# One predicated copy of 1024 columns for two token tiles, and the gate logits and masks of the next batch made in the output stage

## What was changed

Two things are changed. First, the values of two token tiles for one expert are taken together: TensorE fills two neighbouring banks (3 + 3 matmuls), signals once, and one predicated copy of 128x1024 takes the place of two of 128x512; expert 0 is one ScalarE copy of 1024 columns. The four banks now hold two pairs, and a pair of banks is free again only when the whole pair was picked. Second, the gate logits, masks and gate leave the start of the batch: for the first batch they stand in the setup, for the others in the output stage of the batch before. The logits follow output step 30, in bank 2, and the transposes of the output, which use that bank, wait until the maxima were read. VectorE makes the masks before the last addition of the batch, and the gate after it. The three ScalarE copies of the upper parts of head 0 move in between the first value steps.

```diff
-PICKS = [sum(e > 0 for _, e in VALUE_ORDER[:n]) for n in range(T * E + 1)]
+TP = T // 2
+PICKS = [sum(m % E > 0 for m in range(n)) for n in range(TP * E + 1)]
...
+        v_rows = v_sb[:, :, :, :].rearrange("p t h k -> p (t h) k")
...
-        def value_slot(n):
-            return bank((n + 1) % 4)
+        def value_pair(tp):
+            return v_rows[:, 2 * tp * H:(2 * tp + 2) * H, 0:K]
...
# GpSimd, times the gate
-                    done = PICKS[VALUE_ORDER.index((t, E - 1)) + 1]
+                    done = PICKS[(t // 2 + 1) * E]
...
# ScalarE
+            def gate_exp():
+                act.wait_ge(top_ready, upto(top_ready, 1))
+                nc.scalar.activation(gate[:], top[:], ACT.Exp, scale=-1.0).then_inc(topexp_ready, 1)
...
-                upper_parts(0, 0)
-                act.wait_ge(top_ready, upto(top_ready, 1))
-                nc.scalar.activation(gate[:], top[:], ACT.Exp, scale=-1.0).then_inc(topexp_ready, 1)
-                upper_parts(0, 1)
-                upper_parts(0, 2)
-                act.wait_ge(out_stored, upto(out_stored, 0))
                 for n, (t, e) in enumerate(VALUE_ORDER):
-                    if e == 0:
-
-                        act.wait_ge(val_ps, upto(val_ps, n + 1))
-                        nc.scalar.activation(v_sb[:, t, :, 0:K], tiles(value_slot(n), K), ACT.Copy).then_inc(val_first, 1)
+                    if e == 0 and n % 2:
+
+                        tp = t // 2
+                        if tp == 2:
+                            act.wait_ge(out_stored, upto(out_stored, 0))
+                        act.wait_ge(val_ps, upto(val_ps, n // 2 + 1))
+                        nc.scalar.activation(value_pair(tp), tiles(bank(n % 4 - 1, 2), K), ACT.Copy).then_inc(val_first, 1)
                     if n in PROJECTED:
                         projected(PROJECTED[n])
+                    if n in (1, 3, 4):
+                        upper_parts(0, (1, 3, 4).index(n))
...
                 nc.scalar.activation(yT, bank(0, 2), ACT.Copy, scale=gb_sb[:]).then_inc(yT_ready, 1)
+                if not last:
+                    upto.ahead = 1
+                    gate_exp()
+                    upto.ahead = 0
...
# VectorE
-            def batch(b, last):
-
+            def experts_chosen():
                 dve.wait_ge(logit_ps, upto(logit_ps, 1))
-                link(v.tensor_scalar(lg[:], tiles(bank(0), E), SATURATED, None, ALU.min))
+                link(v.tensor_scalar(lg[:], tiles(bank(2), E), SATURATED, None, ALU.min))
                 v.tensor_reduce(top[:], lg[:], AX.X, ALU.max).then_inc(top_ready, 1)
                 dve.wait_ge(top_ready, upto(top_ready, 1))
                 link(v.tensor_tensor(eq[:], lg[:], top[:].unsqueeze(2).broadcast_to([128, T * H, E]), ALU.is_equal))
...
                 link(v.tensor_tensor(mask[:], eq[:], best[:].unsqueeze(2).broadcast_to([128, T * H, E]), ALU.is_equal))
+
+            def gate_values():
                 dve.wait_ge(topexp_ready, upto(topexp_ready, 1))
                 link(v.tensor_scalar(gate[:], gate[:], 1.0, None, ALU.add))
                 v.reciprocal(gate[:], gate[:]).then_inc(gate_ready, 1)
+
+            def batch(b, last):
...
                 for n, (t, e) in enumerate(VALUE_ORDER):
-                    if e == 1:
-                        dve.wait_ge(val_first, upto(val_first, t + 1))
-                    elif e:
-                        dve.wait_ge(val_picked, upto(val_picked, PICKS[n - 1]))
-                    if e:
-                        dve.wait_ge(val_ps, upto(val_ps, n + 1))
+                    m, tp = n // 2, t // 2
+                    if e and n % 2:
+                        if e == 1:
+                            dve.wait_ge(val_first, upto(val_first, tp + 1))
+                        else:
+                            dve.wait_ge(val_picked, upto(val_picked, PICKS[m]))
+                        dve.wait_ge(val_ps, upto(val_ps, m + 1))
                         dve.sem_inc(wait_carried, 1)
-                        pick = mask[:, t * H:(t + 1) * H, e:e + 1].bitcast(u32).broadcast_to([128, H, K])
-                        v.copy_predicated(v_sb[:, t, :, 0:K], pick, tiles(value_slot(n), K)).then_inc(val_picked, 1)
+                        pick = mask[:, 2 * tp * H:(2 * tp + 2) * H, e:e + 1].bitcast(u32).broadcast_to([128, 2 * H, K])
+                        v.copy_predicated(value_pair(tp), pick, tiles(bank(n % 4 - 1, 2), K)).then_inc(val_picked, 1)
...
                 if not last:
                     upto.ahead = 1
                     lower_h2()
+                    experts_chosen()
                     upto.ahead = 0
                 dve.wait_ge(y_ps, upto(y_ps, 1))
                 dve.wait_ge(x1_kept, upto(x1_kept, 1))
                 v.tensor_tensor(out_sb, x1_sb[:], tiles(bank(2, 2)), ALU.add).then_inc(out_ready, 1)
+                if not last:
+                    upto.ahead = 1
+                    gate_values()
+                    upto.ahead = 0
...
# TensorE
+            def logits():
+                pe.wait_ge(h2T_ready, upto(h2T_ready, 1))
+                for t in range(T):
+                    for q in range(0, 128, 64):
+                        last = mm(bank(2)[q:q + 64, t * H * E:(t + 1) * H * E], h2T[:, t * 128 + q:t * 128 + q + 64],
+                                  wg_sb[:], start=True, stop=True)
+                last.then_inc(logit_ps, 1)
...
-                for t in range(T):
-                    for q in range(0, 128, 64):
-                        last = mm(bank(0)[q:q + 64, t * H * E:(t + 1) * H * E], h2T[:, t * 128 + q:t * 128 + q + 64],
-                                  wg_sb[:], start=True, stop=True)
-                last.then_inc(logit_ps, 1)
                 for n, (t, e) in enumerate(VALUE_ORDER):
-                    if n == 1:
+                    if n == 2:
                         pe.wait_ge(out_ready, upto(out_ready, 0))
-                    if n == 3:
                         pe.wait_ge(top_ready, upto(top_ready, 1))
-                    if n >= 4:
-                        t4, e4 = VALUE_ORDER[n - 4]
-                        if e4:
-                            pe.wait_ge(val_picked, upto(val_picked, PICKS[n - 3]))
+                    if n >= 4 and n % 2 == 0:
+                        tp2, e2 = divmod(n // 2 - 2, E)
+                        if e2:
+                            pe.wait_ge(val_picked, upto(val_picked, PICKS[n // 2 - 1]))
                         else:
-                            pe.wait_ge(val_first, upto(val_first, t4 + 1))
+                            pe.wait_ge(val_first, upto(val_first, tp2 + 1))
...
-                    mm(value_slot(n), hi, v_hi[:, e, :], start=True, stop=False)
-                    mm(value_slot(n), hi, v_lo[:, e, :], start=False, stop=False)
-                    mm(value_slot(n), lo, v_hi[:, e, :], start=False, stop=True).then_inc(val_ps, 1)
+                    mm(bank(n % 4), hi, v_hi[:, e, :], start=True, stop=False)
+                    mm(bank(n % 4), hi, v_lo[:, e, :], start=False, stop=False)
+                    last = mm(bank(n % 4), lo, v_hi[:, e, :], start=False, stop=True)
+                    if n % 2:
+                        last.then_inc(val_ps, 1)
...
                 between = {0: h_turned, 2: keys, 5: queries, 9: keys_values, 11: rotated,
-                           13: rotated_back, 16: attended, 18: conv_turned, 26: x1_turned}
+                           13: rotated_back, 16: attended, 18: conv_turned, 26: x1_turned, 30: logits}
...
                 pe.wait_ge(yT_ready, upto(yT_ready, 1))
+                if not last_batch:
+                    upto.ahead = 1
+                    pe.wait_ge(top_ready, upto(top_ready, 1))
+                    upto.ahead = 0
                 transpose_tiles(2, lambda t: yT[:, t * 128:(t + 1) * 128], y_ps)
...
# setup of the first batch
+            experts_chosen()      # VectorE, after lower_h2(); then gate_values()
+            gate_exp()            # ScalarE, after modulated_2()
+            logits()              # TensorE, after x1_turned()
```

More of the change, by code:

```diff
@@ L156, in adaln_block @@
         proj_ready = sem("proj_ready", 2 * HP)
-        val_ps = sem("val_ps", T * E)
-        val_first = sem("val_first", T)
-        val_picked = sem("val_picked", T * (E - 1))
+        val_ps = sem("val_ps", TP * E)
+        val_first = sem("val_first", TP)
+        val_picked = sem("val_picked", TP * (E - 1))
         val_ready = sem("val_ready", T)
@@ L1116, in batch @@
                         max_row(VALUES_ROW[n])
-                pe.wait_ge(val_picked, upto(val_picked, T * (E - 1)))
-                pe.wait_ge(val_first, upto(val_first, T))
+                pe.wait_ge(val_picked, upto(val_picked, TP * (E - 1)))
+                pe.wait_ge(val_first, upto(val_first, TP))
                 pe.wait_ge(max_ready, upto(max_ready, 2 * T))
```

## What the kernel has to compute

```python
# b, n, d = 4, 1024, 128; HEADS, DIM_HEAD, EXPERTS = 8, 64, 8
x = x + ga * attn_ref(layernorm(x) * (1 + ca) + sa)
h = layernorm(x) * (1 + cb) + sb

q = (h @ w_q).reshape(b, n, HEADS, DIM_HEAD).transpose(0, 2, 1, 3)
k = (h @ w_k).reshape(b, n, HEADS, DIM_HEAD).transpose(0, 2, 1, 3)
gates = sigmoid((h @ w_gate).reshape(b, n, HEADS, EXPERTS).transpose(0, 2, 1, 3))
sel = argmax(gates, axis=-1)
gm = one_hot(sel, EXPERTS) * gates
values = einsum('bhne,ehdk,bnd->bhnk', gm, value_experts, h)
sim = einsum('bhid,bhjd->bhij', q * SCALE, k)            # causal mask, softmax
out = einsum('bhij,bhjk->bhik', attn, values)
out = einsum('bhne,ehkd,bhnk->bhnd', gm, output_experts, out)
x = x + gb * out.sum(axis=1)
```

## Where the time went without the edit

| what | before |
|---|---|
| time, median of 3 (lowest to highest) | 1082.56 us (1080.99 to 1082.7) |
| time of the profiled execution | 1079.94 us |
| its span | 1078.1 us |
| TensorE matmul busy | 1019.8 us (95%) |
| VectorE busy | 725.9 us (67%) |
| ScalarE busy | 422.9 us (39%) |
| GpSimd busy | 153.7 us (14%) |
| TensorE on the chain of work that ended last | 84% |
| VectorE on that chain | 6% |
| predicated copies (L758), 224 of 512 columns | 154.1 us, 689 to 759 ns each |
| gate logits of the second batch (L1090), 32 matmuls | 316.60 to 317.75 us |
| masks of the second batch, first to last VectorE instruction | 317.80 to 322.21 us |
| gate of the second batch done | 323.13 us |
| value stage of the second batch | 317.7 to about 379 us |

### One profiled run, no edit

The page is one execution under the profiler, slowest core; times in us unless marked ns, Lnnn a source line. Parts: engine busy times, 40 slices in busy tenths (PEclk is TensorE's granted clock), DMA queues, the critical chain, the costliest instruction groups (busy, mean ns, idle before and its releaser), DMA issues.

```text
span 1078.1 us, 23261 instructions
## 1 busy us (share of the span) xinstructions
PE 1019.8 (95%) x8672; PEld 710.7 (66%) x8672; DVE 725.9 (67%) x1244; ACT 422.9 (39%) x534; POOL 153.7 (14%) x94
## 2 busy tenths in 40 slices
PE   6499899999999989999999989999999998999997
PEld 5377678864457768875546767887554776877543
DVE  4689756647748966656786886665665897664564
ACT  3252355443133245545124316545331523554320
POOL 2602311100000231100000131110000022110000
PEclk9699999999989999999999999999999999999999
DMA  6200000000200000000020000000020000000000
GB/s 250 98 1 1 2 2 3 2 2 1 98 22 2 1 2 2 2 3 2 1 98 23 1 1 2 2 3 2 1 78 1 20 1 2 2 2 3 2 0 20
DMA packets 11394, 20.49 MB, mean 19 GB/s; under 512 B 1297, under 2 KB 9874, under 8 KB 10514
## 3 DMA queue, kind: packets, MB, share of 16 engines
q1 hardware_dynamic: 11138, 18.54, 4.8%
q10 hardware_dynamic: 144, 0.39, 0.1%
HBM read 14.60 MB, written 4.19 MB: 17 GB/s over the span
## 4 chain that ended last, share of the span: by engine, by line
PE 84%; DVE 6%; issue 4%; ACT 3%; POOL 1%; DMA 1%; DVEq 0%; ACTq 0%; SPq 0%; POOLq 0%
PE PS L1181 19%; PE PS L1060 15%; PE PS L1083 13%; PE PS L1026 7%; PE PS L1108 5%; PE PS L1110 5%; PE PS L1109 5%; PE PS L911 4%; PE PS L999 3%; PE PS L1155 2%; PE PS L1069 1%; PE PS L1033 1%; DVE v_sb L758 1%; DVE m L726 1%; POOL v_lo L387 1%
## 5 line engine op out<-in xcount | busy, mean ns | idle before, releaser
L556 ACT ACTIVATE p_sb<-PS 128x1024 f32<-128x1024 f32 (+7 forms) x256 | 155.3, 648 | 237.5 <-PE PS L1069 236.9
L1181 PE MATMUL PS<-qk,o_w 128*128 128x512 f32 x512 | 237.7, 609 | 0.4 <-DVE o_sb L779 0.4
L726 DVE TENSOR_REDUCE m<-PS 128x1 f32<-128x640 f32 (+7 forms) x256 | 183.8, 749 | 67.1 <-PE PS L1033 66.8
L825 DVE SCALAR_TENSOR_TENSOR qk<-PS,cst,qk 128x1024 f32<-128x1024 f32 x128 | 159.3, 1279 | 67.1 <-PE PS L1155 48.7
L1083 PE MATMUL PS<-v_sb,p_sb 128*64 128x65 f32 x4608 | 166.7, 225 | 0.0
L1181 PEld LDWEIGHTS PS<-qk,o_w 128*128 128x128 f32 x512 | 94.2, 193 | 109.3 <-issue 102.6
L758 DVE COPY_PREDICATED v_sb<-p_sb,PS 128x512 f32<-128x512 uint32 x224 | 154.1, 737 | 12.2 <-PE PS L1110 11.8
L1083 PEld LDWEIGHTS PS<-v_sb,p_sb 128*64 128x64 f32 x4608 | 146.2, 138 | 16.8 <-issue 2.4
L1060 PE MATMUL PS<-q_hl,k_hh 128*128 128x512 f32 (+3 forms) x384 | 126.4, 383 | 10.2 <-DVE v_sb L758 5.6
L399 POOL TENSOR_TENSOR k_l<-qk,k_hh 64x1024 fp32r<-64x1024 f32 x32 | 75.9, 2372 | 234.9 <-PE PS L1069 233.6
L1108 PE MATMUL PS<-v_hi,h_hi 128*128 128x512 f32 x256 | 107.8, 421 | 0.4
(11 more groups left out here) (146 smaller groups left out, 1077.3 us busy)
## 6 DMA issues: line engine op xcount, KB each, us to landing
v_lo<-v_lower SPq DMA_DIRECT2D x3, 2048.0 KB, 7.9
x_sb<-x SPq DMA_DIRECT2D x4, 512.0 KB, 4.6
qk<-v_exp SPq DMA_DIRECT2D x1, 2048.0 KB, 10.6
o_w<-o_exp SPq DMA_DIRECT2D x1, 2048.0 KB, 15.8
v_lower<-v_lo SPq DMA_DIRECT2D x1, 2048.0 KB, 6.2
out<-v_sb SPq DMA_DIRECT2D x4, 512.0 KB, 3.0
qk<-consts SPq DMA_DIRECT2D x1, 640.0 KB, 9.2
q_hm<-mrow SPq DMA_DIRECT2D x32, 4.0 KB
```

The lines of the kernel that those rows point to most:

```text
L556: nc.scalar.activation(p_sb[:, h % 2, P_AT[j]:P_AT[j + 1]], src, ACT.Exp, scale=SCALE).then_inc(prob_ready, 1)
L726: v.tensor_reduce(m8[:, h % 2, t:t + 1], max_slot(h, t)[:, 0:128 * (t + 1)], AX.X, ALU.max).then_inc(max_ready, 1)
L825: v.scalar_tensor_tensor(z[:, n % 4, :], bank(4, 2), const("expert_of")[:, c:c + 1], oT[:, h % 4, :], ALU.is_equal, ALU.mult).then_inc(z_r ...
L1181: last = mm(bank(i), o_w[:, n, :], z[:, n % 4, i * 512:(i + 1) * 512], start=n == 0, stop=n == H * EC - 1)
```

## Expected

TensorE was taken to bound the value stage, with VectorE nearly level. Gains of 1.5 + 1.5 + 2.5 less 0.9 and 3 gave about 1.6 to 2 us: 1080.5 us predicted, range 1074.5 to 1087.

## Timing with the edit

The kernel now needs 1.0% more time.

The changed kernel takes 1091.28 us (median of 4, 1089.28 to 1097.65) against 1081.78 us before (median of 4): the ratio is 1.0102, with a 95% interval of 1.0071 to 1.0133. It is slower by about 11 us by the ratio (0.0102 x 1081.78), by 9.5 us between the two medians, where a gain of 2 us was forecast. The profiled execution took 1092.41 us, its span is 1090.5 us.

What follows compares the result with a forecast made beforehand.

Steps and rivals of the forecast that it cites:

- this term of 3 us: Value stage: two pairs cut TensorE's lead, stalling it about 0.3 us where no maximum or projection lies between; 3 us lost.
- The rival in the forecast: Value stage: TensorE stalls 0.3 us and more behind each long reduction, about 14 us, time about 1091 us; slower given 0.27.
- A copy of 1024 columns takes about 1.25 us against 1.4 to 1.5 for two: VectorE's value copies: one long copy replaces two, some 20 us less VectorE work, but off the path.
- The backlog before the transpose of the maxima shrinks: Before the maxima's transpose: VectorE's backlog shrinks with the cheaper copy and masks gone, some 2.5 of 4.5 us.
- The last copy holds the scores back longer: Before the scores: the last copy is half a microsecond longer but meets less backlog; 5.6 us becomes about 6.5.
- The pause of 0.51 us at the start of each looped batch goes: Batch start: masks no longer hold back first copies, about 1.5 us over three batches; setup 1.5 us with its first pause.
- The masks did fit under the projections: Output stage: the moved masks fit under the projections, and logits cost TensorE the same there; no cost was counted.

Runs made afterwards that it cites:

- the reduction behind the copy: Against the changed kernel, score maxima inside a pair (even steps) come one step later, so VectorE copies the pair first and reduces after; 1108.52 us, ratio 1.0233.

## Afterwards

### Why the prediction was wrong

The forecast was 1080.5 us, a gain of 2 us (its terms add up to 1.6); the time was 1091.28 us, outside the range of 1074.5 to 1087.

**The main cause.** From value step 10 to the first score matmul each batch takes 55.2 to 55.4 us instead of 51.6: 14.9 us over four batches, more than the whole loss. By the start times of the steps in the two traces, 12.5 us of this lie between the steps and 2.3 us at the end of the stages. Inside the steps TensorE's weight loads waited 43 times for a copy of VectorE, 12.6 us in all, and before not once; at the end the scores waited 7.9 us instead of 5.6. The cause is the pairing of the banks at both ends. A bank pair goes to VectorE only when its second bank is full, and comes back only when both are copied, so one copy of 1.33 us, the signals and any reduction that VectorE is in must fit within the 1.40 us that TensorE spends on the other pair, plus the few tenths of a maximum. For every third pair (43 of 128) it did not fit, and the wait was 0.29 us on average (12.6 / 43).

**What shows it.** With only the logits and masks moved, and values by single banks, the kernel took as long as before (ratio 1.0006, 0.9982 to 1.0030), so the loss is in the pairs. With pairs but two copies of 512 columns for each, the loss stayed (1.0115): not the long instruction. With pairs of different tiles in turns, so that no copy waits for the one before, it stayed too (1.0100): not the dependence between copies. With every step signalled and copied by itself and only TensorE's release kept in pairs, it was gone (1.0009, 0.9988 to 1.0029; 51.8 to 52.0 us). With the signal in pairs but the release bank by bank, about half of it was gone (1.0054, 1.0035 to 1.0072; 53.3 to 53.5 us), and with it all the waits for copies inside the steps. Either half taken away removes most of these waits or all; it takes both together to make them, and the late signal costs about half of the loss by itself, as all of VectorE's work starts later.

**The step that failed.** The prediction had this mechanism: it set a pair's 1.4 us on TensorE against about 1.7 us for copying one and both signals, and a stall of 0.3 us where nothing lay between. It took such places to be rare and put 3 us for all four batches, as much as 10 stalls of 0.3 us. What failed is this term of 3 us: the steps became 12.5 us longer, with 43 waits. A single stall was sized rightly. At step 62 no maximum, projection or other work lies between. The last matmul of its bank pair starts at 378.64 us, the copy 0.54 us later, and TensorE goes on 0.06 us after the end of the copy. Without the wait it would have gone on at 380.26 (380.03 + 0.23), 0.31 us earlier.

```profile
378.64 0.39 PE L1133 MATMUL PS<-v_hi,p_rounded 128*128 128x512 f32 x1
...
379.18 1.33 DVE L772 COPY_PREDICATED v_sb<-p_sb,PS 128x1024 f32<-128x1024 uint32 x1 [0.76 <-PE PS L1133]
...
380.03 0.40 PE L1133 MATMUL PS<-v_hi,p_rounded 128*128 128x512 f32 x1
380.57 0.50 PE L1131 MATMUL PS<-v_hi,h_hi 128*128 128x512 f32 x1
```

But such a place came once in each batch, 0.4 us each with the step behind it. What the term left out are the reductions. A maximum, which gives TensorE 0.1 to 0.5 us more work, gives VectorE a reduction of 0.3 to 1.2 us, and where it lies inside a pair the reduction goes ahead of that pair's copy. Of the 3.1 us that the steps of the second batch take more than in the kernel before, 1.5 us lie at steps 14, 26, 38, 44, 50 and 56 (0.17 to 0.39 us each), which need a pair with a maximum inside. Another 0.7 us lie at and behind steps 22, 28, 40 and 46, which need the pair that VectorE copied next after one with a maximum inside. At step 34 the 0.35 us are no wait for a copy: TensorE waited for the last maximum of head 0 to make the transposes, and VectorE had first done the lower query parts of head 1 (1.22 us) and a copy. The rival in the forecast, a stall of 0.3 us in some 12 places of each batch, 14 us in all and about 1091 us, is close to what happened: 11 waits a batch, 12.6 us.

**The other steps, one by one.**

- A copy of 1024 columns takes about 1.25 us against 1.4 to 1.5 for two, and 20 us of VectorE's work goes. Wrong in both numbers: it took 1.33 us, two neighbouring ones of 512 had taken 1.37, and all copies together went from 154.1 to 148.8 us. In addition 24 of them stood 0.2 us idle for the copy before, 5.6 us in all, since both now write the same tiles; before, neighbouring copies wrote different tiles. This is the whole saving again. VectorE's busy time is 725.2 us against 725.9.
- The backlog before the transpose of the maxima shrinks, 4.5 us of waits to about 2. Wrong in sign: 6.5 us, as copies start later.
- The last copy holds the scores back longer, 5.6 to 6.5 us. Right in direction, too small: 7.9 us.
- The pause of 0.51 us at the start of each looped batch goes, as the masks hold back the first copies there, and so do some of the logits in the setup, 1.5 us each. The size held: value steps 0 to 9 are 1.7 us shorter in sum and the setup 1.8 us in the profiled execution. The reason was in part misread. The pause was a wait for ScalarE's first copy, four times, 2.1 us in all, and ScalarE had stood idle 5.1 us for VectorE's maximum of the logits and had the upper parts to make first. With logits and masks moved but the upper parts left where they were, steps 0 to 9 took 46.7 us in sum, against 46.5 before and 44.8 in the change, so moving the logits alone did not shorten them. The masks did fit under the projections: TensorE's pause behind the last projection of a batch is 1.58 us, before 1.83, and it does not wait there for VectorE. But with this part of the change alone no gain in the time could be measured.
- Not in the prediction: the longer pauses moved where the granted clock falls. It went to half for 3.4 us right behind the value stage in three of four batches, and the heads of these took 1.9, 1.6 and 0.8 us longer; but the output stages had 6.8 us less at half clock and the setup 3.4 us less, and the time at half clock was the same (35.0 us of each span). In the comparison of the two profiled executions it nearly cancels: heads and output stages together are 1.1 us longer.

### What to carry to other kernels

When a ring of four buffers is turned into two pairs, the lead is not the same: what must fit into the producer's time for one pair is the whole latency of the other one, that is consumer start, full copy, both signals, and the longest foreign work that can stand in the consumer's queue ahead of it. Do this sum at the worst place and not with mean loads; here a copy of 1.33 us, about 0.36 us for the tail of the last matmul and the two signals (0.54 us from that matmul's start to the copy, less the 0.23 us of the matmul itself, and 0.05 us from the copy's end to TensorE's next step), and a reduction of up to 1.2 us stood against 1.40 us and the 0.5 us at most of a maximum. No kernel here had the long copy without the loss. A third pair of banks may give the lead back; this is not shown, as all eight banks were in use and it was not tried.

### What the runs showed of the hardware

- A predicated copy from PSUM took 0.737 us for 512 columns and 1.329 us for 1024, so 1.16 ns a column and about 0.15 us fixed (1.329 - 0.737 = 0.592 us for 512 columns). The Trainium skill, in "Vector Engine (DVE) Microarchitecture Reference", under "Measured stream behaviour on trn2", has 1.04 ns a column plus about 75 ns for built-in operations, which would make 1.14 us of 1024 columns, an estimate by that page; the measurement of this case is higher and decides.
- VectorE started the next of two independent copies before the recorded end of the first (two of 512 columns in 1.37 us, in the kernel before), and stood idle 0.23 us after it where the second waited for the first's result. The Trainium skill, in "VectorE: DVE Perf Modes", under "The DRAIN you can't avoid", says that a semaphore between neighbouring operations costs nothing extra; here the dependent ones cost 0.2 us more. The timelines of the kernel before and of the change:

```profile
344.80 1.37 DVE L758 COPY_PREDICATED v_sb<-p_sb,PS 128x512 f32<-128x512 uint32 x2
```
```profile
358.40 1.32 DVE L772 COPY_PREDICATED v_sb<-p_sb,PS 128x1024 f32<-128x1024 uint32 x1 [0.23 <-DVE v_sb L772]
```

- TensorE's granted clock (1.2 GHz at half, 2.4 at full) fell to half right behind the value stage in 3 of 4 batches of the change, where TensorE had waited in many steps and then stood idle 2.0 us. It fell there in 2, 3 and 3 of 4 batches of the three other kernels that had both (two short copies for a pair, pairs in turns, the reduction behind the copy). It fell there in none where TensorE had not waited in the steps for a copy, even with the same 2.0 us at the end (pairs signalled together but released bank by bank). The kernel before, with 1.4 us at the end, shows none there either. The Trainium skill, in "TensorE: Matmul & The Clock Gate", under "Part 1: The HAM clock gate", tells that the clock is throttled by default and activity releases it; the falls agree with this, and why one batch of the change was spared is open.
